# A four-layer graph network on one core: the second layer's accumulator banks, its fused logit product, its order on ScalarE, and its copies taken off GpSimd

### Which function is being tuned?

```python
def layer0(t, x, A, alpha, W, b):        # mean of neighbours, one linear layer
    A_prime = a * A;  diagonal += 1 - a
    x = (1 / A_prime.sum(axis=1))[:, None] * A_prime @ x
    return relu(x @ W.T + b)
def layer1(states, adj, ...):            # message and GRU cell
    agg = adj @ states
    msg = relu(agg @ W_msg.T + b_msg)
    return gru_cell(msg, states, W_ih, W_hh, b_ih, b_hh)
def layer2(x, adj, weight, att_src, att_dst, bias):      # attention, 4 heads of 32
    h = (x @ weight.T).reshape(n, 4, 32)
    C = sum(h * att_src)[None, :, :] + sum(h * att_dst)[:, None, :]
    tau = adj.T[..., None] * exp(maximum(0.2 * C, C))
    return einsum('mnh,nhf->mhf', adj.T[..., None] * tau / tau.sum(1), h) + bias
def layer3(z, dist, W, B, mu, sigma):    # sensitivity of distances under 0.5
    S = where(mask, exp(-(1 / r - 1 / mu) ** 2 / (2 * sigma ** 2)), 0)
    return S @ (z @ W + B)
x = layernorm(x + layer0(x, adj))
x = layernorm(x + layer1(x, adj))
x = layernorm(x + layer2(x, adj))
x = layernorm(x + layer3(x, adj))
```

### What was edited?

- The second layer's sums go by turns into PSUM bank 7 (even chunks) and bank 0 (odd chunks); TensorE no longer waits for ScalarE to have taken the sum of the chunk before. The transposition that used bank 7 uses bank 6.
- The 8 logit columns stand beside the 128 columns of the weight, so one product of 136 columns for each tile gives both, in banks 1 and 2, two tiles each. The exponentials read from there, and VectorE makes g in two instructions (one a bank) and not one.
- On ScalarE the message's relu comes ahead of the Ln and Exp of `kept_seed(c, 0)`; before it came after them.
- ScalarE writes the transposed chunk into `xt` itself, and VectorE normalises the first layer's chunks into `xb` itself. GpSimd's two copies and their waits are gone; its addition into `xa` stays.
- Three loops are written out: TensorE's of the first and second layers, and ScalarE's of the second.

```diff
+        def acc(c):
+            return bank[0] if c % 2 else bank[7]
+        def with_logits(t0, t1):
+            return ps[:, 1:3, 0:2 * (F + 2 * HEADS)].rearrange("p b (t k) -> p b t k", t=2)[:, :, :, t0:t1]
...
# GpSimd
-            with pool.Fori(0, NCH) as c:
-                pool.wait_ge(l0_norm, c + 1)
-                nc.gpsimd.tensor_copy(xb[:, chunk(c)], stage[:, :]).then_inc(l0_x_kept, 1)
...
-                pool.wait_ge(l1_xt, c + 1)
-                nc.gpsimd.tensor_copy(xt[:, chunk(c)], stageT[:, :]).then_inc(l1_xt_kept, 1)
...
# TensorE
-                transpose(bank[3], stage, l0_tr)
+                transpose(bank[3], xb[:, c * CH:(c + 1) * CH], l0_tr)
...
-            with pe.Fori(2, NCH) as c:
+            for c in range(2, NCH):
                 l0_chunk(c, tail=True)
...
             def l1_attend(c):
                 pe.wait_ge(l1_xt, c + 1)
+                wide = F + 2 * HEADS
                 for t in range(TPC):
-                    last = mm(bank[2][:, t * 2 * HEADS:(t + 1) * 2 * HEADS], stageT[:, t * P:(t + 1) * P], ws[:, :],
-                              start=True, stop=True)
-                for t in range(TPC):
-                    last = mm(bank[1][:, t * P:(t + 1) * P], stageT[:, t * P:(t + 1) * P], wp[:, W2T:W2T + F],
-                              start=True, stop=True)
+                    last = mm(bank[1 + t // 2][:, t % 2 * wide:(t % 2 + 1) * wide],
+                              xt[:, c * CH + t * P:c * CH + (t + 1) * P], w2s, start=True, stop=True)
                 last.then_inc(l1_g_ps, 1)
...
                     block_loaded(pe, 1, c, b)
-                    if tail and b == 0:
-                        pe.wait_ge(l1_acc_taken, c)
-                    products(1, xb, c, b, l1_mult)
+                    products(acc(c), xb, b, l1_mult)
...
-            with pe.Fori(2, NCH) as c:
+            for c in range(2, NCH):
                 l1_chunk(c, tail=True)
...
# ScalarE
-            def l1_stage_xt(c, first=False):
+            def l1_keep_xt(c):
                 act.wait_ge(l1_tr, c + 1)
-                if not first:
-                    act.wait_ge(l1_xt_kept, c)
-                fn(stageT[:, :], bank[7], ACT.Copy).then_inc(l1_xt, 1)
+                fn(xt[:, chunk(c)], bank[6], ACT.Copy).then_inc(l1_xt, 1)
...
+            def l1_take(c):
+                act.wait_ge(l1_mult, (c + 1) * NBLK)
+                fn(agg[:, :], acc(c), ACT.Copy).then_inc(l1_acc_taken, 1)
...
             def l1_chunk(c, first_tail=False):
-                act.wait_ge(l1_mult, c * NBLK)
-                fn(agg[:, :], bank[0], ACT.Copy).then_inc(l1_acc_taken, 1)
+                l1_take(c - 1)
                 if not first_tail:
                     l1_exp(c - 2)
                 kept_sense(c - 1, 2)
+                l1_relu(c - 1)
                 kept_seed(c, 0)
                 kept_store(c - 1, 2)
-                l1_relu(c - 1)
                 kept_sense(c - 1, 3)
...
-            with act.Fori(2, NCH) as c:
-                o.enter(c, 2, 2 * KEPT + 1)
+            for c in range(2, NCH):
                 l1_chunk(c)
...
# VectorE
             def l0_finish(c, first=False):
                 rstd(l0_seed, c)
-                if not first:
-                    dve.wait_ge(l0_x_kept, c)
-                    dve.wait_ge(l0_tr, c)
-                normalise(pre, l0_norm)
+                normalise(pre, l0_norm, xb[:, chunk(c)])
...
             def l1_attend(c):
                 dve.wait_ge(l1_exps, 3 * c + 3)
-                es = en[:, :, :].rearrange("p t h -> p (t h)")[:, bass.ds(c * TPC * HEADS, TPC * HEADS)]
-                v.tensor_tensor(by_head(gat[:, chunk(c)]), by_head(bank[1]),
-                                es.unsqueeze(2).broadcast_to([P, TPC * HEADS, FO]), ALU.mult).then_inc(l1_g, 1)
+                es = en[:, bass.ds(c * TPC, TPC), :].rearrange("p (b t) h -> p b t h", b=2)
+                g = gat[:, chunk(c)].rearrange("p (b t h f) -> p b t h f", b=2, t=2, h=HEADS)
+                heads = with_logits(0, F).rearrange("p b t (h f) -> p b t h f", h=HEADS)
+                for b in range(2):
+                    last = v.tensor_tensor(g[:, b, :, :, :], heads[:, b, :, :, :],
+                                           es[:, b, :, :].unsqueeze(3).broadcast_to([P, 2, HEADS, FO]), ALU.mult)
+                last.then_inc(l1_g, 1)
```

More of the change, by code:

```diff
@@ L113, in gnn_layers_kernel @@
         wd = sb("wd", [P, HEADS, P])
-        ws = sb("ws", [P, 2 * HEADS])
+        ws = wp[:, W2N:W2N + 2 * HEADS]
+        w2s = wp[:, W2T:W2T + F + 2 * HEADS]
         sc = sb("sc", [P, 8])
@@ L149, in gnn_layers_kernel @@
         neg_h = attd[:, :, :].rearrange("p h m -> p (h m)")
-        sel_n = wp[:, W2N:W2N + 2 * FO]
-        sel_d = wp[:, W2N + 2 * FO:W2N + 2 * FO + 2 * HEADS]
+        sel_n = wp[:, W2N + 2 * HEADS:W2N + 2 * HEADS + 2 * FO]
+        sel_d = wp[:, W2N + 2 * HEADS + 2 * FO:W2N + 4 * HEADS + 2 * FO]
         wd_h = sb("wd_h", [P, NT, 2])
@@ L399, in setup, with products @@
                 pe.wait_ge(s_ident, 2)
-            def products(layer, x, c, b, done):
+            def products(to, x, b, done):
                 for t in range(TPB):
                     jt = b * TPB + t
-                    last = mm(bank[0], x[:, jt * P:(jt + 1) * P], ring[:, b % RING, t, :],
+                    last = mm(to, x[:, jt * P:(jt + 1) * P], ring[:, b % RING, t, :],
                               start=(jt == 0), stop=(jt == NT - 1))
@@ L437, in l0_chunk @@
                         pe.wait_ge(s_xa[b], 16)
-                    products(0, xa, c, b, l0_mult)
+                    products(bank[0], xa, b, l0_mult)
                     if not tail and b == RING + 1:
@@ L479, in l1_transpose @@
                 pe.wait_ge(l1_norm, c + 1)
-                transpose(bank[7], stage, l1_tr)
+                transpose(bank[6], stage, l1_tr)
             def l1_attend(c):
                 pe.wait_ge(l1_xt, c + 1)
+                wide = F + 2 * HEADS
                 for t in range(TPC):
-                    last = mm(bank[2][:, t * 2 * HEADS:(t + 1) * 2 * HEADS], stageT[:, t * P:(t + 1) * P], ws[:, :],
-                              start=True, stop=True)
-                for t in range(TPC):
-                    last = mm(bank[1][:, t * P:(t + 1) * P], stageT[:, t * P:(t + 1) * P], wp[:, W2T:W2T + F],
-                              start=True, stop=True)
+                    last = mm(bank[1 + t // 2][:, t % 2 * wide:(t % 2 + 1) * wide],
+                              xt[:, c * CH + t * P:c * CH + (t + 1) * P], w2s, start=True, stop=True)
                 last.then_inc(l1_g_ps, 1)
@@ L495, in l1_chunk @@
                         l0_degree(NCH - 1)
-                        pe.wait_ge(l0_acc_taken, NCH)
-                        pe.wait_ge(l0_x_kept, NCH - 1)
+                        pe.wait_ge(l0_norm, NCH - 1)
                     if first and b == NBLK - 1:
-                        pe.wait_ge(l0_x_kept, NCH)
+                        pe.wait_ge(l0_norm, NCH)
                     block_loaded(pe, 1, c, b)
-                    if tail and b == 0:
-                        pe.wait_ge(l1_acc_taken, c)
-                    products(1, xb, c, b, l1_mult)
+                    products(acc(c), xb, b, l1_mult)
                     if first and b == 0:
@@ L527, in _ @@
             pe.wait_ge(l1_npre, NCH)
-            pe.wait_ge(l1_xt_kept, 1)
+            pe.wait_ge(l1_xt, 1)
             for h in range(2):
@@ L639, in l2_chunk @@
                         l2_spread(c + 1, (nt - 21) // 2, bank[6])
-            pe.wait_ge(l1_xt_kept, NCH)
+            pe.wait_ge(l1_xt, NCH)
             pe.wait_ge(l2_consts, 1)
@@ L688, in _ @@
             fn(wd[:, :, :].rearrange("p h m -> p (h m)"), bank[2], ACT.Copy).then_inc(s_wd, 1)
-            fn(ws[:, :], bank[3][:, 0:2 * HEADS], ACT.Copy).then_inc(s_wd, 1)
+            fn(ws, bank[3][:, 0:2 * HEADS], ACT.Copy).then_inc(s_wd, 1)
             act.dma_start(xt[:, 2 * CH:], x_T[:, 2 * CH:]).then_inc(s_xt_rest, 16)
@@ L773, in l1_candidate, with at @@
                 act.preload_act_table_set(LN_EXP)
-            def l1_stage_xt(c, first=False):
+            def l1_keep_xt(c):
                 act.wait_ge(l1_tr, c + 1)
-                if not first:
-                    act.wait_ge(l1_xt_kept, c)
-                fn(stageT[:, :], bank[7], ACT.Copy).then_inc(l1_xt, 1)
+                fn(xt[:, chunk(c)], bank[6], ACT.Copy).then_inc(l1_xt, 1)
+            def l1_take(c):
+                act.wait_ge(l1_mult, (c + 1) * NBLK)
+                fn(agg[:, :], acc(c), ACT.Copy).then_inc(l1_acc_taken, 1)
             def l1_exp(c):
                 act.wait_ge(l1_g_ps, c + 1)
[L783 to L787, removed]
+                def at(x):
+                    return x[:, c * TPC:(c + 1) * TPC, :].rearrange("p (b t) h -> p b t h", b=2)
+                src, dst = with_logits(F, F + HEADS), with_logits(F + HEADS, F + 2 * HEADS)
+                fn(at(en), src, ACT.Exp).then_inc(l1_exps, 1)
```

(20 more changed lines are left out.)

### What does the profiler show before the change?

One profiled execution on the slowest core, in us unless ns is written; L12 is line 12 of the kernel. 1 busy time (PEld: TensorE's weight loads), 2 busy tenths in 40 slices (PEclk: granted clock), 3 DMA queues, 4 the chain that ended last, 5 costly groups with the idle time before them and its releaser, 6 DMA issues. The chain is left out here.

```text
span 1673.9 us, 24852 instructions
## 1 busy us (share of the span) xinstructions
PE 1540.0 (92%) x8502; PEld 584.7 (35%) x8502; DVE 1487.4 (89%) x2080; ACT 1016.8 (61%) x1224; POOL 871.9 (52%) x303
## 2 busy tenths in 40 slices
PE   7999998999999779998998989989899995988887
PEld 3444444444444322322322222232222222433333
DVE  5788888899999789898997979989899998999996
ACT  1000006999999755655555555546556548999995
POOL 0010011111111279999898989989899992111210
PEclk9999999999999879999999999999999997999999
DMA  9778788888888512222221222222122224777661
GB/s 385 249 284 280 275 284 306 312 336 330 323 314 320 209 73 77 102 79 100 76 88 65 101 77 88 89 77 101 68 86 101 86 92 194 277 263 270 263 269 45
DMA packets 43864, 310.32 MB, mean 185 GB/s; under 512 B 4993, under 2 KB 4994, under 8 KB 6658
## 3 DMA queue, kind: packets, MB, share of 16 engines
q1 hardware_dynamic: 39026, 273.91, 44.6%
q10 hardware_dynamic: 4752, 35.13, 5.2%
HBM read 273.37 MB, written 35.65 MB: 185 GB/s over the span
## 5 line engine op out<-in xcount | busy, mean ns | idle before, releaser
L356 POOL TENSOR_TENSOR work<-work,ring 128x1536 f32<-128x1536 f32 (+1 forms) x256 | 745.0, 2946 | 52.2 <-DVE work L1298 52.0
L1298 DVE SCALAR_TENSOR_TENSOR work<-ps,wn,ring 128x512 f32<-128x512 f32 x1024 | 680.4, 742 | 57.5 <-PE ps L619 57.2
L619 PE MATMUL ps<-work,gat 128*32 128x512 f32 x1280 | 274.7, 606 | 13.9 <-POOL work L356 13.9
L589 PE MATMUL ps<-work,gat 128*32 128x512 f32 x512 | 266.6, 603 | 20.1 <-issue 13.3
L576 PE MATMUL ps<-work,en 128*1 128x512 f32 x1024 | 270.1, 600 | 13.3 <-DVE work L1298 13.3
L619 PE MATMUL ps<-work,wp 128*32 128x512 f32 x512 | 267.2, 604 | 0.0
L601 PE MATMUL ps<-ring,wd_a 128*3 128x512 f32 x512 | 266.4, 602 | 0.0
L578 PE MATMUL ps<-work,wd_m 128*3 128x512 f32 x512 | 265.2, 600 | 0.0
L577 PE MATMUL ps<-work,wd_h 128*2 128x512 f32 x512 | 265.2, 600 | 0.0
L666 PE MATMUL ps<-work,xt 128*128 128x512 f32 x512 | 228.6, 601 | 27.2 <-ACT work L953 25.4
L900 ACT ACTIVATE work<-work 128x512 f32<-128x512 f32 x256 | 161.1, 629 | 140.2 <-DVE work L1298 138.9
(11 more groups left out here) (207 smaller groups left out, 2857.4 us busy)
## 6 DMA issues: line engine op xcount, KB each, us to landing
ring<-in_adjT_dram SPq DMA_DIRECT2D x160, 1024.0 KB, 4.9
ring<-in_adj_dram SPq DMA_DIRECT2D x64, 1024.0 KB, 4.8
s_kept<-work ACTq DMA_DIRECT2D x32, 1024.0 KB, 5.6
work<-s_kept SPq DMA_DIRECT2D x32, 1024.0 KB, 4.8
out_dram<-stage SPq DMA_DIRECT2D x8, 256.0 KB, 5.4
xt<-in_x_T_dram ACTq DMA_DIRECT2D x1, 1536.0 KB, 8.1
xa<-in_x_nat_dram SPq DMA_DIRECT2D x1, 1024.0 KB, 13.5
wp<-in_wpack_dram SPq DMA_DIRECT2D x1, 704.0 KB, 16.1
```

Source lines behind the costliest of these rows:

```text
L356: nc.gpsimd.tensor_tensor(tau2[:, nt % NTAU, 0:k, :], tau[:, nt % NTAU, 0:k, :], a.unsqueeze(1).broadcast_to([P, k, CH]), ALU.mult).then_i ...
L589: mm(bank[7][0:FO, :], g_m, tau2[:, slot, MASKED, :], **flags)
L619: last = mm(bank[4][h * FO:(h + 1) * FO, :], g, tau2[:, slot, h, :], **flags)
L1298: v.scalar_tensor_tensor(out=tau[:, nt % NTAU, h, :], in0=bank[h], scalar=wn[:, nt, h:h + 1], in1=a, op1=ALU.mult, op0=ALU.is_lt if h == M ...
```

### What were the times without the change?

| What | Before |
|---|---|
| median of 3 runs | 1675.54 us (1672.66 to 1678.0) |
| the profiled execution: time, span | 1675.7 us, 1673.9 us |
| PE busy | 1540.0 us (92%) |
| DVE busy | 1487.4 us (89%) |
| ACT busy | 1016.8 us (61%) |
| POOL busy | 871.9 us (52%) |
| POOL copy `xb<-stage` (line 338) | 8 times, mean 2783 ns |
| POOL addition `xa<-stage,bc` (line 342) | 8 times, mean 4783 ns |

### Faster or slower?

New time over old: 0.9852, so faster.

The kernel takes 1650.14 us (median of 4 runs, 1645.77 to 1653.29) against 1674.1 us (4 runs, 1672.4 to 1678.0) for the kernel before: a ratio of 0.9852, 95% interval 0.9822 to 0.9882, 24 us faster. The span of the profiled execution went from 1673.9 to 1647.9 us.

What follows compares the result with a forecast made beforehand. ScalarE was taken to set the second layer's pace. Savings of 4.5 (chunk turns), 2.3 (run-out) and 1 (first layer), less 1, made about 7 us: 1669 us expected, 1662 to 1676 with 8 chances in 10.

Steps and rivals of the forecast that it cites:

- The written-out loops as a danger: Written-out loops fetch code over DMA queues already 0.85 busy; with relu waits, about 1682 us; slower given 0.11.
- The wait at the chunk's turn: Second layer: without GpSimd's `xt` copy VectorE's refinement ends sooner, saving ScalarE's 0.6 to 0.7 us wait in about seven chunks.
- The run-out: End of the second layer: one set of attention products and a refinement without the copy beside it save 2.3 us.
- the wait for the attention products: Second layer's run-out: one set of 136 columns instead of two sets shortens the exponentials' wait by about 1.8 us.
- a refinement freed of the copy: Second layer's run-out: VectorE's refinement ahead of g, without GpSimd's copy beside it, saves another 0.5 us.
- The first layer: First layer: losing the `xb` copies and TensorE's loop saves 1 us.
- the relu: Second layer, ScalarE: the earlier relu may wait for the message; 1 us taken off in all, with one more VectorE instruction.
- ScalarE sets the second layer's pace: Second layer: ScalarE is busy 33.98 of 35 us, so only about 1.0 us idle plus the run-out can be won.
- TensorE no longer waits for ScalarE to take a sum: Second layer: TensorE's wait for the taken sum is off the path, so its removal was given no gain.

### Why was the prediction wrong?

It forecast faster, by about 7 us, and the kernel was faster, but the time (1650 us) lies far below the range (1662 to 1676), and the main cause was not among its terms. What its sum did cover, everything outside the third layer, gave 2.7 us. That the direction came out as forecast is luck: with the third layer's loop put back in its old place, the changed kernel was as slow as the one before.

**The main cause.** The change writes out TensorE's loops of the first two layers, and with its other edits this moved the code of the third layer's loop against the 16 KB blocks in which TensorE fetches instructions. After each jump back, TensorE fetches the loop's first block and then the next one. Before, the first block held about 20 instructions of the body, so TensorE stood still for 3.4 to 4.8 us and then ran at 1.2 GHz for some microseconds; after, it held about 80, and the stop was 0.4 to 1.4 us without the clock's fall. A turn of the loop went from 100.8 to 96.5 us, and the third layer gave 23.3 of the 26.0 us between the two profiled executions. Two runs show the cause: with 60 instructions more ahead of the loop, the changed kernel took 1671.7 us again; and the kernel before with 194 instructions more ahead of the loop, and none of the banks, products, orders or copies of the change, took 1650.2 us, 21.9 us of it won in the third layer. The step that failed is that the prediction looked only at the layers that the diff touches and gave the third layer no term at all, without a reason; it changed by 23.3 us.

**The written-out loops as a danger.** The prediction's way to a slower time was that they fetch code over busy queues. They did fetch more (76 blocks and not 70 in the whole kernel) at no visible cost. Their effect came from where they put the code behind them, and the sign was the other one. The loops written out alone, in the kernel before, took 1635.2 us: there TensorE kept the third layer's loop and fetched nothing for five turns.

**The wait at the chunk's turn, 4 to 5 us.** The prediction said that VectorE's refinement takes 3.25 us because GpSimd copies `xt` beside it. The copy is gone and it takes 3.27 us; ScalarE waits 0.72 us and not 0.67, and the period from chunk to chunk is 38.8 us and not 38.7. The step failed in naming the culprit: two GpSimd instructions touched the refinement, the end of GpSimd's addition of the bias and the copy, and the prediction picked the one that the change removes. The rows with 2.29 us that it took for a refinement beside no copy lie beside no addition either. With the addition cut to 8 of 128 columns in the changed kernel the refinement took 2.29 us, the wait went, and the period was 37.8 us.

**The run-out, 2.3 us.** The number was right: 2.5 us by the trace, from 29.6 to 27.1 us between the last take and the exponentials. Of its two terms one held: the wait for the attention products fell by 1.6 us, against 1.8 forecast. The other, 0.5 us from a refinement freed of the copy, did not come: that refinement took 3.25 us before and 3.27 after. The remaining 0.9 us are luck: the message's product fell outside the stretch of lower clock and took 1.12 us and not 2.08.

**The first layer, 1 us, and the relu, 1 us against.** The first layer ended 1.3 us sooner, but 1.1 of that stood already at its first take (40.4 against 39.3 us), ahead of all that the change does in that layer; the term was worth nothing that can be told from this, the more so as this layer differed by 3 us between runs with the same code in it. The relu hardly waits where it now stands, 0.1 us in five turns in all, as the prediction thought likely.

**That ScalarE sets the second layer's pace** was right, and it is why it brought nothing that TensorE no longer waits for ScalarE to take a sum and has 1.3 us less work in 35. With 60 instructions put in ahead of the third layer's loop to undo its move, everything else in the change together came to a ratio of 0.9991 (0.997 to 1.0012) to the kernel before. Those instructions cost 3.1 us of their own in the second layer and that run's third layer was 3.8 us longer than before, so a few us may be hidden in it.

### What carries over to other kernels?

When a change adds or removes instructions ahead of a long hardware loop, look at the loop's turns in both traces, even if the diff does not touch it: the place of its code is a term of the sum, and a few instructions of padding are a control that tells it from the change's own worth. An "issue" wait of some microseconds at the same product of every turn, with packets on the instruction queue beside it, is the sign to look for, also where the profile names another engine for one turn of it. And before a slow instruction is put down to a neighbour, list all neighbours that overlap it, those that stay too.

### What did the runs show of the hardware that was not expected?

- A loop body of about 1706 instructions (by TensorE's records of a turn) ran five turns without a single fetch of code when it stood at one place, with branches of 0.21 to 0.24 us, and with about nine fetches a turn and branches of 3.3 to 3.8 us in four other kernels, where the first block ended 19 or about 80 instructions into the body. By the count of instructions, taken as an estimate, the body touches 7 blocks of 256 where it stayed and 8 where it did not; that this decides it was not tried by itself. The Trainium skill, "Advanced Engine Details and Errata", section "ISA Cache", gives TensorE 128 KB in lines of 16 KB and says "Only 2 cache lines!". The run without fetches speaks against two lines on TensorE: a jump back over six blocks cost 0.2 us.
- The cost of a stop is more than its length: before the change a hole of 3.4 to 4.8 us at the second block, with the clock's fall behind it, and the jump's own stop made a turn about 7 us longer than 93.8 us; in the change a hole of 0.4 to 1.4 us made it 2.7 us longer. On average of the five turns before, TensorE stood still for 4.0 us in the hole and 1.1 us at the jump, which leaves 1.9 us for the lower clock, granted for 3.4 to 6.8 us of each turn (an estimate, by what is left over). In the change it is 1.0 us in the hole and 1.2 us at the jump.
- GpSimd's addition of 128x512 took 5.3 us beside a busy VectorE and 1.30 us at the end of the second layer, where VectorE had just gone idle; cut to 128x32 it still took 4.26 us beside a busy one (0.25 us at the end), so about 4 us of the 5.3 are waiting and not work, an estimate from these rows. The refinement that its end overlaps by 1.1 us is longer by 1.0 us.
